# Statistics in batches of 16 groups, a ring of 40, and stores issued from ScalarE's queue

**Trace summary.** One profiled execution on the slowest core, in us unless ns is written; L12 is line 12 of the kernel. 1 busy time (PEld: TensorE's weight loads), 2 busy tenths in 40 slices (PEclk: granted clock), 3 DMA queues, 4 the chain that ended last, 5 costly groups with the idle time before them and its releaser, 6 DMA issues.

```text
span 1692.7 us, 51394 instructions
## 1 busy us (share of the span) xinstructions
PE 1668.3 (99%) x20740; PEld 1658.6 (98%) x20740; DVE 1400.2 (83%) x2514; ACT 1248.7 (74%) x2114; POOL 1174.2 (69%) x1029
## 2 busy tenths in 40 slices
PE   6999999999999999999999999999999999999998
PEld 6999999999999999999999999999999999999998
DVE  7988888888888888888888888888888888888874
ACT  4677777777777777777777777777777777777775
POOL 3677777777777777777777776776767777677775
PEclk8999999999999999999999999999999999999999
DMA  9999999999999999999999999999999999999997
GB/s 276 316 328 321 325 320 320 326 326 324 329 308 319 326 325 324 322 328 317 327 321 319 316 326 322 329 324 321 325 322 323 325 324 321 323 328 327 321 318 224
DMA packets 667067, 540.25 MB, mean 319 GB/s; under 512 B 8272, under 2 KB 536784, under 8 KB 666832
## 3 DMA queue, kind: packets, MB, share of 16 engines
q1 hardware_dynamic: 666832, 536.97, 106.3%
HBM read 268.50 MB, written 268.44 MB: 317 GB/s over the span
## 4 chain that ended last, share of the span: by engine, by line
PE 66%; DMA 23%; DVE 6%; SPq 2%; issue 2%; ACT 0%; POOL 0%; DVEq 0%; ACTq 0%; POOLq 0%
PE t_ps L421 38%; DMA x_ring<-x_dram 23%; PE y_ps L435 9%; PE y_ps L438 9%; PE y_ps L437 9%; DVE x_ring L320 3%; DVE part_stats L243 3%; SPq L192 1%; PE chain_ps L446 1%; SPq L184 0%; SPq L218 0%; ACT t_sb L369 0%; ACT th L369 0%; POOL tl L395 0%; DVE sum_of_means L254 0%
## 5 line engine op out<-in xcount | busy, mean ns | idle before, releaser
L395 POOL TENSOR_TENSOR tl<-t_sb,th 128x1024 f16<-128x1024 f32 x512 | 1093.5, 2136 | 508.6 <-ACT t_sb L369 471.6
L421 PE MATMUL t_ps<-dct,x_ring 128*128 128x128 f32 x8192 | 1035.7, 280 | 8.9 <-DMA x_ring<-x_dram 5.8
L369 ACT ACTIVATE th<-t_ps,inverse 128x512 f16<-128x512 f32 x1024 | 704.8, 688 | 403.1 <-PE t_ps L421 368.0
L421 PEld LDWEIGHTS t_ps<-dct,x_ring 128*128 128x128 f32 x8192 | 961.4, 193 | 9.3 <-issue 5.8
L320 DVE SCALAR_TENSOR_TENSOR x_ring<-y_ps,undo,x_ring 128x1024 f32<-128x1024 f32 x513 | 654.8, 1276 | 130.9 <-PE y_ps L438 129.7
L243 DVE BATCH_NORM_STATS2 part_stats<-x_ring 128x6 f32<-128x512 f32 x1024 | 653.8, 681 | 127.2 <-DMA x_ring<-x_dram 127.2
L435 PE MATMUL y_ps<-dh,th 128*128 128x128 f16 x4096 | 712.5, 219 | 1.4 <-POOL tl L395 1.4
L438 PE MATMUL y_ps<-dh,tl 128*128 128x128 f16 x4096 | 712.6, 219 | 0.0
L437 PE MATMUL y_ps<-dl,th 128*128 128x128 f16 x4096 | 712.5, 219 | 0.0
L369 ACT ACTIVATE t_sb<-t_ps,inverse 128x512 f32<-128x512 f32 x1024 | 706.2, 690 | 0.0
L437 PEld LDWEIGHTS y_ps<-dl,th 128*128 128x128 f16 x4096 | 400.8, 98 | 5.9
(11 more groups left out here) (20 smaller groups left out, 136.7 us busy)
## 6 DMA issues: line engine op xcount, KB each, us to landing
out_dram<-x_ring SPq DMA_DIRECT2D x255, 1024.0 KB, 9.4
x_ring<-x_dram SPq DMA_DIRECT2D x254, 0.5 KB, 9.7
x_ring<-x_dram SPq DMA_DIRECT2D x4, 512.0 KB, 6.4
out_dram<-x_ring SPq DMA_DIRECT2D x1, 512.0 KB, 5.7
out_dram<-x_ring SPq DMA_DIRECT2D x2, 256.0 KB, 4.9
dct<-dct_dram SPq DMA_DIRECT2D x1, 64.0 KB, 1.8
```

The costliest lines, as they stand in the source:

```text
L369: last = nc.scalar.activation(into, t, ACT.Identity, scale=inverse[:, b, 1, i:i + 1])
L395: nc.gpsimd.tensor_tensor(tl[:, g % SPLIT_RING, :], t_sb[:, g % T_RING, :], th[:, g % SPLIT_RING, :], ALU.subtract).then_inc(tl_done, 1)
L421: last = nc.tensor.matmul(t_ps[n % T_BANKS][:, i % (BANK // P) * P:(i % (BANK // P) + 1) * P], x_ring[:, s, i * P:(i + 1) * P], dct[:, :], ...
```

**Starting point.**

| What | Value |
|---|---|
| time, median of 3 runs (lowest to highest) | 1695.39 us (1694.2 to 1698.12) |
| the profiled execution's own time | 1694.53 us |
| its span in the trace | 1692.7 us |
| TensorE (PE) busy | 1668.3 us, 99% |
| VectorE (DVE) busy | 1400.2 us, 83% |
| ScalarE (ACT) busy | 1248.7 us, 74% |
| GpSimd (POOL) busy | 1174.2 us, 69% |
| moved by DMA | 540.25 MB, mean 319 GB/s |
| packets of the transfers' queue | 106.3% of 16 engines' span |
| chain that ended last | PE 66%, DMA 23%, DVE 6% |

**Computes.**

```python
def _L0_conv_ref(x):
    Wx = dct_filter(W)
    Wy = dct_filter(H)
    y = jnp.einsum('bchw,vw->bchv', x, Wx)
    return jnp.einsum('bchv,kh->bckv', y, Wy)

def _gn(v, G=32, eps=1e-5):
    g = v.reshape(B_, G, C_ // G, H_, W_)
    m = jnp.mean(g, axis=(2, 3, 4), keepdims=True)
    s = jnp.var(g, axis=(2, 3, 4), keepdims=True)
    return ((g - m) / jnp.sqrt(s + eps)).reshape(v.shape)

x = x + _L0_conv_ref(_gn(x))
```

**Change tried.** After the first 64 groups the batches of statistics hold 16 groups where they held 8; the first 64 groups have two batches of 4 and seven of 8. The ring has 40 slots. The sync queue issues loads alone, each as soon as its slot has been stored. ScalarE's queue issues the stores, the store of groups g-5 and g-4 ahead of the scaling of group g. VectorE's statistics, 15 groups ahead at first, take one more group in each of eight steps between groups 24 and 52, and are 23 groups ahead from there on.

```diff
@@ -34,9 +34,9 @@
 EPS = 1e-5
 
 PAIR = 2
-BATCH = 8
-RING = 32
-LOAD_AHEAD = 28
+BATCH = 16
+RING = 40
+STORE_LAG = 4
 T_RING = 2
 T_BANKS = 3
 SPLIT_RING = 3
@@ -46,7 +46,7 @@
 D_GAIN = 64.0
 
 
-FIRST_BATCHES = (BATCH // 2, BATCH // 2)
+FIRST_BATCHES = (4, 4, 8, 8, 8, 8, 8, 8, 8)
 FIRST_CHAINS = (-4, 0, 5, 11)
 QUICK_PLACES = {(0, 2): [0], (1, 0): [1, 2, 3, 4], (1, 2): [5, 6, 7, 8], (2, 0): [9], (2, 1): [10, 11, 12, 13, 14]}
 CHAIN_PLACES = {(0, 2): [0], (2, 1): [1, 2], (2, 2): [3, 4], (4, 1): [5, 6, 7, 8], (5, 2): [9], (6, 0): [10, 11, 12],
@@ -58,7 +58,8 @@
 ROOT_PLACE = 6
 FIRST_ROOTS = (0, 3, 8, 14)
 CHAIN_AHEAD = 7
-STATS_AHEAD = CHAIN_AHEAD + BATCH
+STATS_AHEAD = CHAIN_AHEAD + 8
+MORE_AHEAD = range(24, 56, 4)
 SINGLE_LOADS = 4
 CHAIN = 15
 RATES = 4
@@ -82,7 +83,6 @@
 
 def build(nc, x, dct_t, out):
     groups = x.shape[0] * x.shape[1] // IMAGES
-    assert groups % RING == 0
     sizes = [*FIRST_BATCHES, *[BATCH] * ((groups - sum(FIRST_BATCHES)) // BATCH)]
     assert sum(sizes) == groups
     starts = [sum(sizes[:m]) for m in range(len(sizes))]
@@ -186,33 +186,6 @@
                     pairs_in[g // PAIR],
                 ).then_inc(loaded[s], 16)
 
-            def store(g):
-                s = slot(g) // PAIR
-                sp.wait_ge(added, g + 1)
-                sp.dma_start(
-                    pairs_out[g // PAIR],
-                    x_ring[:, s * PAIR:(s + 1) * PAIR, :].rearrange("p g (i w) -> p (g i) w", w=P),
-                ).then_inc(stored[s], 16)
-
-            def store_part(g, first, images):
-                s, i = slot(g) // PAIR, g % PAIR * IMAGES + first
-                if first + images < IMAGES:
-                    sp.wait_ge(last_half, 1)
-                else:
-                    sp.wait_ge(added, g + 1)
-                sp.dma_start(
-                    pairs_out[g // PAIR][:, i:i + images, :],
-                    x_ring[:, slot(g), first * P:(first + images) * P].rearrange("p (i w) -> p i w", w=P),
-                ).then_inc(stored[s], 16)
-
-            def step(g):
-                if g % PAIR == PAIR - 1:
-                    if inside(g) and g != groups - 1:
-                        store(g)
-                    ahead = g + LOAD_AHEAD + 1 - PAIR
-                    if inside(ahead):
-                        load(ahead)
-
             def load_one(g):
                 first = g % PAIR * IMAGES
                 sp.dma_start(
@@ -223,13 +196,10 @@
             sp.dma_start(dct[:, :], dct_t).then_inc(dct_loaded, 16)
             for g in range(SINGLE_LOADS):
                 load_one(g)
-            for g in range(SINGLE_LOADS - LOAD_AHEAD, groups):
-                step(g)
-            store_part(groups - 2, 0, IMAGES)
-            store_part(groups - 1, 0, IMAGES // 2)
-            store_part(groups - 1, IMAGES // 2, IMAGES // 2)
+            for g in range(SINGLE_LOADS, groups, PAIR):
+                load(g)
             for s in range(RING // PAIR):
-                sp.wait_ge(stored[s], (groups // RING + (2 if s == RING // PAIR - 1 else 0)) * 16)
+                sp.wait_ge(stored[s], ((groups - s * PAIR + RING - 1) // RING + (2 if s == (groups - 1) % RING // PAIR else 0)) * 16)
 
         @block.vector
         def _(dve):
@@ -331,12 +301,18 @@
                         for step in CHAIN_PLACES.get((past, place), ()):
                             stats_chain(m, step)
 
+            def stats_at(g):
+                if g in FIRST_STATS:
+                    return FIRST_STATS[g]
+                first = g + STATS_AHEAD + sum(1 for more in MORE_AHEAD if more < g)
+                return first, first + (2 if g in MORE_AHEAD else 1)
+
             def step(g):
                 chain_at(g, 0)
                 if inside(g - RESIDUAL_LAG):
                     residual(g - RESIDUAL_LAG)
                 chain_at(g, 1)
-                for ahead in range(*FIRST_STATS.get(g, (g + STATS_AHEAD, g + STATS_AHEAD + 1))):
+                for ahead in range(*stats_at(g)):
                     if inside(ahead):
                         group_stats(ahead)
                 chain_at(g, 2)
@@ -370,18 +346,43 @@
                                                     scale=inverse[:, b, 1, i:i + 1])
                     last.then_inc(t_copied, 1)
 
+            def store(g):
+                s = slot(g) // PAIR
+                act.wait_ge(added, g + 1)
+                act.dma_start(
+                    pairs_out[g // PAIR],
+                    x_ring[:, s * PAIR:(s + 1) * PAIR, :].rearrange("p g (i w) -> p (g i) w", w=P),
+                ).then_inc(stored[s], 16)
+
+            def store_part(g, first, images):
+                s, i = slot(g) // PAIR, g % PAIR * IMAGES + first
+                if first + images < IMAGES:
+                    act.wait_ge(last_half, 1)
+                else:
+                    act.wait_ge(added, g + 1)
+                act.dma_start(
+                    pairs_out[g // PAIR][:, i:i + images, :],
+                    x_ring[:, slot(g), first * P:(first + images) * P].rearrange("p (i w) -> p i w", w=P),
+                ).then_inc(stored[s], 16)
+
             def take_root(m):
                 n = sizes[m]
                 act.wait_ge(chain_done, m * CHAIN + 9)
                 nc.scalar.activation(root[:, :, 0:n], var[:, :, 0:n], ACT.Sqrt).then_inc(root_done, 1)
 
             for g in range(groups):
+                if inside(g - STORE_LAG) and (g - STORE_LAG) % PAIR == PAIR - 1:
+                    store(g - STORE_LAG)
                 if g in FIRST_ROOTS:
                     take_root(FIRST_ROOTS.index(g))
                 m = chain_starting.get(g - ROOT_PLACE)
                 if m is not None:
                     take_root(m)
                 copy_t(g)
+            store(groups - PAIR - 1)
+            store_part(groups - 2, 0, IMAGES)
+            store_part(groups - 1, 0, IMAGES // 2)
+            store_part(groups - 1, IMAGES // 2, IMAGES // 2)
 
         @block.gpsimd
         def _(pool):
```

**Outcome.** Change in run time: -0.48%.

The changed kernel took 1688.76 us (median of 6 runs, 1688.04 to 1689.17); the kernel before took 1696.72 us (1694.2 to 1698.12) beside it. The ratio is 0.9952, with a 95% interval of 0.9941 to 0.9964: 8.0 us faster, where 12.4 us were forecast, and inside the forecast range. The profiled execution has a span of 1686.8 us, 5.9 us less than before.

The account below looks back on a forecast made before the run. The prediction took TensorE to bound the kernel, with the DMA engines' limit almost on top of it. From 1695.4 us it took 12.9 us for totals and added nothing: 1682.5 us, forecast as 1683 us, range 1676 to 1705 us.

Parts of the forecast that it names:

- The totals: On TensorE's path: batches of 16 after the first 64 groups remove 56 totals at 0.23 us each, 12.9 us.
- Added on the path: nothing: On ScalarE's queue: issuing stores adds nothing, as an issue under 1.6 us fits ScalarE's free time per pair of groups.
- The strongest way to slower: On ScalarE: each store's issue holds it 2.88 us, a pair takes 7.73 us, the kernel about 2015 us; slower overall 0.24.
- full engines that would take the gain back: On the DMA engines: 492 transfers at 322 GB/s take 1602 us, then steps and last stores: 1690 us or a little more.

**Why the prediction held in direction and missed a cost.**

**The totals, as predicted.** The prediction took 56 totals, TensorE's small products for the statistics, away at 0.23 us, 12.9 us. With the queues and the ring as changed but batches of 8 kept throughout, the kernel took 1700.8 us, 12.3 us more than the changed kernel. A group's time went from 3.236 to 3.209 us between 200 and 1600 us. This is the main cause of the gain.

**"Added on the path: nothing" is the step that failed.** The prediction expected a store's issue to cost ScalarE under 1.6 us for a pair of groups, its free time. Over the whole span that held, at a median of 0.378 us. While the loads run ahead to fill the 40 slots it did not: between 80 and 140 us the median issue held ScalarE for 4.9 us and the longest for 6.34 us, TensorE was busy 48.28 of 56 us from 84 to 140 us, and the kernel was three groups behind the one before at 200 us. From the residual of group 10 (VectorE's addition of the input, a group's last step; groups are counted from 0) to that of group 30 it took 74.3 us, where the kernel before took 63.4 us: the fill cost 10.9 us. When the ring was filled slowly, the median issue there was 0.40 us, TensorE was busy 56.00 of 56 us, those 20 groups took 63.4 us, and the kernel took 1681.5 us for 1688.5 us on the same chip, with 16 totals more. A limit on loads that was too loose gave part of this: a median issue of 3.0 us, 51.42 of 56 us busy, 70.8 us for the 20 groups, 1684.9 us. The extra statistics of VectorE are not the cause, as with them left out the 20 groups still took 74.8 us. The Trainium skill, Perfetto Trace Analysis, "DMA Instruction — HWDGE (DVE, Sync)", says that the sequencer that issues a transfer is free for its next instruction only when all descriptors are made; the trace agrees, as ScalarE's next scaling began 0.13 us after the issue of 6.34 us had ended.

**A gain was left out.** The prediction saw VectorE wait for loads on the one queue, but put no price on ending that wait. From the residual of group 30 to the last one the kernel before took 1558.0 us; with two queues and the larger ring, and batches of 8 as before, it took 1553.8 us, 4.3 us less, and with the fewer totals as well 1541.3 us. The loads held VectorE for 127.2 us in all before, and for 4.0 us after the change.

**The strongest way to slower was real, but did not last.** The prediction put the issue at 2.88 us for every store, with 2015 us as the time. The issue was that long only while the ring filled, with transfers at 340 to 372 GB/s between 80 and 140 us. Once the ring was full, a load waits for a slot, the transfers follow TensorE's pace at 328 to 330 GB/s from 200 to 1400 us, and an issue lasts 1.15 us at most from 200 to 1600 us.

**The DMA engines were not full.** The prediction read the share of 1.08 at 322 GB/s as full engines that would take the gain back, with the last load at about 1602 us and 1690 us as the time. At the same share of 1.08 two queues moved 364 GB/s, and the last load began at 1565.7 us; that 1690 us lies near the measured time is a coincidence. The limit lay in the one queue. In the kernel before, the median issue on it took 3.21 us for a load and 2.88 us for a store, 6.1 of the 6.5 us of a pair of groups, and no fortieth of the span moved more than 329 GB/s, where two queues reached 371 GB/s. With batches of 16 and all transfers on the sync queue they ran at 324 to 326 GB/s, VectorE waited 287 us for loads, and the kernel took 1699.7 us, more than the kernel before. Whether it is the issuing itself or the order of a store ahead of each load that limits the one queue, the runs don't separate. So the second queue makes the smaller part of the gain, but without it most of the gain of the totals was not taken: from group 60 on that kernel was 4.5 us faster than the kernel before, and it had lost 9.0 us from group 30 to group 60. The Trainium skill, DMA: Bandwidth & Descriptors, "Issuing engines are not separate DMA queues", says that several issuing engines save only the sequencer's time, "which is usually small relative to the DMA itself"; here the issues took 6.1 of the 6.5 us of a pair on the one queue, so what a second queue saves was not small.

**The sum.** In the traces the terms add up: 10.9 us more for the fill, 16.8 us less from group 30 on (12.5 us for the totals and 4.3 us for the second queue and the larger ring, as the trace with batches of 8 divides them) and 0.1 us less at the start and the end make 6 us less, as the spans do (1692.7 and 1686.8 us). The forecast of 1683 us came within 6 us of the measured 1688.8 us partly by luck, as a loss of 10.9 us put at nothing stands against a gain of 4.3 us left out. By the medians the gain was 8.0 us in the first measurement and 2.1 us in a later one: the changed kernel took 1688.8 and 1688.5 us, the kernel before 1696.7 and 1690.6 us. Why the kernel before differs by 6 us stays open: two traces of it, neither of a run at its median, differ by 2.1 us in span, of which 0.8 us lies before group 10 and 1.3 us between group 30 and the end.

**What to carry to other kernels.**

An engine that computes on the critical path can issue stores cheaply as long as the transfers have room, here at 0.378 us each; look at the stretch where they don't, the filling of a ring, and fill it slowly. A saving on the bounding engine counts only if loads can follow the faster pace: check how often a consumer waits for loads before, and whether store and load share one queue in order.

**What the runs showed of the hardware.**

The DMA share of the profile does not tell whether the engines could move more: it was 1.08 at 322 GB/s on one queue and 1.08 at 364 GB/s on two. The issue of one 1 MiB store lasted from 0.378 us to 6.34 us in the same kernel: 0.378 us in the median of the span, and 4.9 us in the median between 80 and 140 us, while loads ran ahead on the other queue. The kernel bound by TensorE took the same time in two measurements within 0.3 us (1688.8 and 1688.5 us), while the one with all transfers on one queue differed by 6 us (1696.7 and 1690.6 us).
